# Setup transfers spread over three issuing engines, and W turned by pass-through products

## What was changed

ScalarE issues three transfers in place of fifteen. GpSimd issues the ids, the scales and the bias column over its software queue, SyncE the adapter's two matrices between the pieces of W. `turn_w` is given `is_transpose=True`. Four things move with that: the turn of the adapter's B from ahead of the third piece of W to behind the fourth, its eviction to two pieces later, the copy of the adapter's A two pieces later and the mask behind the last piece, and the first `cond_y` one piece later.

```diff
--- before.py
+++ after.py
@@ -346,14 +346,18 @@
                              ).then_inc(w_in[jc], 16)
 
             load_codes(0)
-            load_w(0)
-            load_w(1)
+            for jc in range(3):
+                load_w(jc)
+            sp.dma_start(ad_braw[:, :], ad_b.rearrange("n r d -> (n r) d")).then_inc(ad_b_in, 16)
+            load_w(3)
+            sp.dma_start(ad_araw.rearrange("p (n q) r -> p n (q r)", n=NAD),
+                         ad_a.rearrange("n (p q) r -> p n (q r)", p=P)).then_inc(ad_a_in, 16)
+            load_w(4)
+            load_codes(1)
+            load_w(5)
             load_x(0)
-            for jc in range(2, 5):
-                load_w(jc)
-            load_codes(1)
-            for jc in range(5, DC):
-                load_w(jc)
+            load_w(6)
+            load_w(7)
             load_x(1)
             start_out(0)
 
@@ -371,13 +375,20 @@
 
         @block.gpsimd
         def _(pool):
-            pool.memset(cond_bd[:, :, :], 0.0).then_inc(bd_zeroed, 1)
             pool.memset(ident[:, :], 0.0).then_inc(ident_ready, 1)
             pool.wait_ge(ident_ready, 1)
             pool.affine_select(out=ident[:, :], in_=ident[:, :], compare_op=ALU.not_equal, fill=1.0, base=0,
                                pattern=[[-1, P]], channel_multiplier=1).then_inc(ident_ready, 1)
             pool.iota(part_i[:, :], pattern=[[0, 1]], base=0, channel_multiplier=1).then_inc(part_ready, 1)
             pool.memset(one[:, :], 1.0).then_inc(consts_ready, 1)
+            pool.memset(cond_bd[:, :, :], 0.0).then_inc(bd_zeroed, 1)
+            pool.dma_start(cond_ids[:, :], cond_id.rearrange("(a s) -> a s", a=1)).then_inc(ids_in, 16)
+            pool.dma_start(ad_ids[:, :], adapter_id.partition_broadcast(P)).then_inc(ad_ids_in, 16)
+            for kind, src in enumerate((gate_scales, up_scales)):
+                pool.dma_start(gu_scales[:, 0:FULL, kind, :],
+                               src[0:FULL * P, :].rearrange("(c p) b -> p c b", p=P)).then_inc(gu_scales_in, 16)
+                pool.dma_start(gu_scales[kind * REM:(kind + 1) * REM, FULL, 0, :], src[FULL * P:HID, :]
+                               ).then_inc(gu_scales_in, 16)
 
             def load_conds(t):
                 slot = t % CR
@@ -437,6 +448,10 @@
             pool.wait_ge(bd_zeroed, 1)
             for t in range(CR):
                 load_conds(t)
+            pool.dma_start(bias_c[:, :], bias0.rearrange("(q p) -> p q", p=P),
+                           allow_slow_non_contiguous=True).then_inc(bias_in, 16)
+            pool.dma_start(d_scales[:, :, :], down_scales.rearrange("(t p) b -> p t b", p=P)
+                           ).then_inc(d_scales_in, 16)
             pool.wait_ge(consts_ready, 1)
             for t in range(NT):
                 if t > 0:
@@ -477,21 +492,6 @@
             act.dma_start(lb, lora_b.rearrange("n (p q) r -> p n (q r)", p=P)).then_inc(lora_in, 16)
             act.dma_start(lw[:, :], lora_w.partition_broadcast(P)).then_inc(lora_in, 16)
             act.dma_start(la[:, :], lora_a.rearrange("n r d -> (n r) d")).then_inc(lora_in, 16)
-            act.dma_start(cond_ids[:, :], cond_id.rearrange("(a s) -> a s", a=1)).then_inc(ids_in, 16)
-            act.dma_start(ad_braw[:, :], ad_b.rearrange("n r d -> (n r) d")).then_inc(ad_b_in, 16)
-            for kind, src in enumerate((gate_scales, up_scales)):
-                act.dma_start(gu_scales[:, 0:FULL, kind, :],
-                              src[0:FULL * P, :].rearrange("(c p) b -> p c b", p=P)).then_inc(gu_scales_in, 16)
-                act.dma_start(gu_scales[kind * REM:(kind + 1) * REM, FULL, 0, :], src[FULL * P:HID, :]
-                              ).then_inc(gu_scales_in, 16)
-            act.dma_start(ad_araw.rearrange("p (n q) r -> p n (q r)", n=NAD),
-                          ad_a.rearrange("n (p q) r -> p n (q r)", p=P)).then_inc(ad_a_in, 16)
-            act.dma_start(ad_ids[:, :], adapter_id.partition_broadcast(P)).then_inc(ad_ids_in, 16)
-            act.dma_start(bias_c[:, :], bias0.rearrange("(q p) -> p q", p=P),
-                          allow_slow_non_contiguous=True).then_inc(bias_in, 16)
-            act.dma_start(d_scales[:, :, :], down_scales.rearrange("(t p) b -> p t b", p=P)
-                          ).then_inc(d_scales_in, 16)
-
             def line(n, k):
                 if n >= NU:
                     return
@@ -566,7 +566,7 @@
                 some_lines(at, 2 if jc < 4 else 1)
                 at += 2 if jc < 4 else 1
                 evac_w(jc)
-                if jc == 2:
+                if jc == 4:
                     act.wait_ge(setup_t, 2)
                     act.wait_ge(ad_at_ready, 1)
                     act.activation(ad_bt[:, :, :].rearrange("p q t -> p (q t)"), ps_t[:, :], ACT.Copy
@@ -738,18 +738,18 @@
                 some_steps(at, 2 if jc < 2 else 1)
                 at += 2 if jc < 2 else 1
                 low_w(jc)
-                if jc == 1:
+                if jc == 3:
                     dve.wait_ge(ad_a_in, 16)
                     dve.tensor_copy(ad_at[:, :, :, :], ad_araw.rearrange("p n (q r) -> p q n r", q=DC)
                                     ).then_inc(ad_at_ready, 1)
-                    dve.wait_ge(part_ready, 1)
-                    dve.tensor_scalar(part_ad[:, :], part_i[:, :], RANK.bit_length() - 1, None, ALU.logical_shift_right
-                                      ).then_inc(mask_step, 1)
-                    dve.wait_ge(mask_step, 1)
-                    dve.tensor_copy(part_f[:, :], part_ad[:, :]).then_inc(mask_step, 1)
-                    dve.wait_ge(mask_step, 2)
-                    dve.wait_ge(ad_ids_in, 16)
-                    dve.tensor_scalar(mask[:, :], ad_ids[:, :], part_f[:, 0:1], None, ALU.is_equal).then_inc(mask_step, 1)
+            dve.wait_ge(part_ready, 1)
+            dve.tensor_scalar(part_ad[:, :], part_i[:, :], RANK.bit_length() - 1, None, ALU.logical_shift_right
+                              ).then_inc(mask_step, 1)
+            dve.wait_ge(mask_step, 1)
+            dve.tensor_copy(part_f[:, :], part_ad[:, :]).then_inc(mask_step, 1)
+            dve.wait_ge(mask_step, 2)
+            dve.wait_ge(ad_ids_in, 16)
+            dve.tensor_scalar(mask[:, :], ad_ids[:, :], part_f[:, 0:1], None, ALU.is_equal).then_inc(mask_step, 1)
             assert at == STEPS_SETUP
             low_y(0, 0)
             low_y(0, 1)
@@ -824,7 +824,7 @@
                 wait(pe, we_lo_ready, jc - 1)
                 for q in range(DC):
                     pe.matmul(ps_w[jc % 2][:, q * P:(q + 1) * P], w_stage[jc][:, q, :], ident[:, :],
-                              start=q % 4 == 0, stop=False)
+                              start=q % 4 == 0, stop=False, is_transpose=True)
 
             def add_lora(jc):
                 for h in range(2):
@@ -904,14 +904,15 @@
             pe.wait_ge(setup_evac, 1)
             add_lora(0)
             add_lora(1)
-            pe.wait_ge(ad_b_in, 16)
-            for q in range(DC):
-                ins = pe.transpose(ps_t[:, q * P:(q + 1) * P], ad_braw[:, q * P:(q + 1) * P], ident[:, :])
-            ins.then_inc(setup_t, 1)
             for jc in range(2, DC):
                 turn_w(jc)
                 add_lora(jc)
-                if jc == DC - 3:
+                if jc == 3:
+                    pe.wait_ge(ad_b_in, 16)
+                    for q in range(DC):
+                        ins = pe.transpose(ps_t[:, q * P:(q + 1) * P], ad_braw[:, q * P:(q + 1) * P], ident[:, :])
+                    ins.then_inc(setup_t, 1)
+                if jc == DC - 2:
                     cond_y(0)
             pe.wait_ge(setup_evac, 2)
             pe.wait_ge(ad_at_ready, 1)
```

## What the kernel has to compute

```python
# block 1: conditional channel mixing, then a linear layer with a low-rank addition
y  = einsum('bct,bcd->bdt', x, cond_w[itok_B_0_15])          # 64 x 64 per sample
h  = einsum('bsd,nrd->nbsr', y, lora_A)                       # n = 8, r = 16
x1 = x + y @ W.T + bias + einsum('nbsr,nor->bso', h, lora_B * (2 * lora_weights))
# block 2: a rank-16 adapter chosen per sample, then a gated FFN with 4-bit codes
z  = (x1 @ B[itok_B_3_7].T) @ A[itok_B_3_7].T
Wg, Wu, Wd = (NF4[codes] * scales for gate, up, down)         # 2752 hidden, blocks of 64
out = x1 + (silu(z @ Wg.T) * (z @ Wu.T)) @ Wd.T
```

## The kernel as it stood

| | before |
|---|---|
| median of three runs | 1138.74 us |
| the profiled execution's own time | 1141.51 us |
| its span | 1139.8 us |
| PE busy | 1049.5 us (92%) |
| DVE busy | 815.0 us (72%) |
| ACT busy | 803.3 us (70%) |
| POOL busy | 206.9 us (18%) |
| mean granted TensorE clock | 0.973 of full speed |

### Its profile

The page is one execution under the profiler, slowest core; times in us unless marked ns, Lnnn a source line. Parts: engine busy times, 40 slices in busy tenths (PEclk is TensorE's granted clock), DMA queues, the critical chain, the costliest instruction groups (busy, mean ns, idle before and its releaser), DMA issues.

```text
span 1139.8 us, 14701 instructions
## 1 busy us (share of the span) xinstructions
PE 1049.5 (92%) x5448; PEld 876.0 (77%) x5448; DVE 815.0 (72%) x814; ACT 803.3 (70%) x960; POOL 206.9 (18%) x277
## 2 busy tenths in 40 slices
PE   2789999999999876899999999999999999999995
PEld 2478988888888664777788888788878877787773
DVE  0677878787878788888887888878887888611110
ACT  0767767777777688878887888888888888622231
POOL 2002131323111211212122121111112211111110
PEclk9799999999999988999999999999999999999998
DMA  9515427245433367545545555554554555344444
GB/s 262 149 56 142 120 71 188 80 113 150 94 77 74 61 128 126 106 90 105 96 106 90 103 100 114 95 107 93 111 101 94 101 94 102 56 74 74 74 74 74
DMA packets 69353, 117.64 MB, mean 103 GB/s; under 512 B 12834, under 2 KB 45090, under 8 KB 69282
## 3 DMA queue, kind: packets, MB, share of 16 engines
q0 software_dynamic: 17152, 59.25, 33.3%
q1 hardware_dynamic: 41824, 54.79, 16.0%
q10 hardware_dynamic: 10306, 2.65, 1.1%
HBM read 57.96 MB, written 67.11 MB: 110 GB/s over the span
## 4 chain that ended last, share of the span: by engine, by line
PE 42%; DVE 27%; ACT 16%; issue 11%; ACTq 3%; DVEq 0%; POOL 0%
DVE val L666 16%; PE ps_z L851 10%; PE ps_z L971 8%; ACT ring L506 8%; PE ps_y L971 6%; DVE val L668 6%; PE ps_gu L955 4%; PE ps_gu L893 3%; ACT inter L605 3%; PE ps_t L885 2%; PE ps_y L840 2%; PE ps_t L893 2%; PE ps_gu L868 2%; ACTq L485 2%; ACT staged L619 1%
## 5 line engine op out<-in xcount | busy, mean ns | idle before, releaser
L506 ACT ACTIVATE ring<-codes 128x1024 f32<-128x1024 int32 x455 | 457.8, 1055 | 117.8 <-DVE val L666 114.5
L666 DVE TENSOR_TENSOR val<-val,ring 128x1024 f32<-128x1024 f32 x260 | 318.5, 1225 | 17.1 <-issue 0.2
L668 DVE SCALAR_TENSOR_TENSOR val<-ring,val 128x1024 f32<-128x1024 f32 x195 | 238.6, 1224 | 28.5 <-ACT ring L506 20.7
L786 DVE TENSOR_TENSOR inter<-ps_gu,inter 128x512 f32<-128x512 f32 x88 | 60.8, 691 | 160.8 <-ACT inter L605 160.6
L463 POOL DMA_DIRECT2D out<-staged x96 | 83.2, 869 | 398.7 <-ACT staged L619 397.9
L851 PE MATMUL ps_z<-we_hi,y_hi 128*128 128x512 f32 x256 | 105.1, 411 | 3.1 <-DVE y_lo L711 3.1
L605 ACT ACTIVATE inter<-ps_gu 128x512 f32<-128x512 f32 x88 | 51.6, 587 | 79.9 <-PE ps_gu L955 79.9
L851 PE MATMUL ps_z<-we_hi,y_lo 128*128 128x512 f32 x256 | 100.6, 393 | 0.0
L851 PE MATMUL ps_z<-we_lo,y_hi 128*128 128x512 f32 x256 | 100.4, 392 | 0.0
L971 PE MATMUL ps_y<-wd_late_hi,in_hi 128*128 128x512 f32 (+1 forms) x256 | 82.1, 402 | 4.4 <-DVE in_lo L792 4.4
L406 POOL TENSOR_TENSOR st_hi<-ga_f,one 128x128 fp32r<-128x128 f32 x42 | 27.1, 646 | 316.4 <-ACT ga_f L541 316.2
(11 more groups left out here) (101 smaller groups left out, 1842.9 us busy)
## 6 DMA issues: line engine op xcount, KB each, us to landing
out<-staged POOLq DMA_DIRECT2D x96, 512.0 KB, 5.4
codes<-in_L_ffn_gate_codes SPq DMA_DIRECT2D x21, 512.0 KB, 3.8
codes<-in_L_ffn_up_codes SPq DMA_DIRECT2D x21, 512.0 KB, 3.7
codes<-in_L_ffn_down_codes SPq DMA_DIRECT2D x21, 512.0 KB, 4.1
xs<-in_x SPq DMA_DIRECT2D x16, 512.0 KB, 3.7
out<-in_L_ffn_bias SPq DMA_DIRECT2D x4, 2048.0 KB, 13.8
out<-xs POOLq DMA_DIRECT2D x16, 512.0 KB, 5.6
w_stage<-in_L_ffn_W SPq DMA_DIRECT2D x8, 512.0 KB, 11.4
```

The costliest lines, as they stand in the source:

```text
L506: act.activation(ring[:, (k - 1) % RING, :], codes[:, n % 2, :], ACT.Identity, bias=offset, scale=slope).then_inc(lines, 1)
L666: ins = dve.tensor_tensor(v, v, line, pick)
L668: ins = dve.scalar_tensor_tensor(out=v, in0=line, scalar=add, in1=v, op0=ALU.add, op1=pick)
L786: dve.tensor_tensor(inter[0:rows, q % 2, :], ps_u[0:rows, :], inter[0:rows, q % 2, :], ALU.mult).then_inc(inter_ready, 1)
```

## On the chip

The kernel now needs 1.7% less time.

The changed kernel takes 1121.81 us (median of four runs, 1119.32 to 1122.79), the kernel before on the same chip 1140.5 us (1137.9 to 1142.72): a ratio of 0.9834 with a 95% interval of 0.9803 to 0.9864, 18.7 us by the medians. The prediction was 1119 us.

A forecast was written before the change was run, and what follows sets the result against it. The prediction took ScalarE's queue, issuing fifteen transfers before it computes, as the bound. It summed 1138.7 - 23 (phase A sooner) + 3 (GpSimd's scales and TensorE's clock) to about 1119 us, between 1110 and 1132.

The forecast's parts named there:

- The main cause: ScalarE's queue: fifteen transfers before computing, first large scales transfer holding it 11.45 us; with three left, free after about 4 us.
- The first low-rank product: TensorE in setup: inputs at 11.77 us, some 2 us scaling, turns, 2 us eviction; start near 18 us, 18 us earlier.
- From there to phase A: Setup after the first low-rank product: 33.15 us before, less 5.5 us for turns; phase A near 45.5 us, 23 us sooner.
- The pass-through turns: TensorE's turns of W: 0.87 us in place of 1.79 us; six still to come give 6 x 0.92 = 5.5 us.
- GpSimd's scales: Large scales transfers at some 5 ns a row, issued by about 30 us; 3 us allowed for VectorE's wait and TensorE's lower clock.
- the forecast's strongest way to a slower kernel: GpSimd's scales at 9 ns a row or worse land beyond 60 us; time near 1146 us; chance of slower 0.05.
- The sum: Whole kernel: 1138.7 - 23 + 3, about 1119 us, with the setup saving reaching the end through phases A and B.

## Afterwards

### Why the prediction was right in size, and where a step failed

**The main cause.** ScalarE's issue of 13 transfers had kept it from its first activation until 30.94 us; with three it starts at 5.19 us. This is shown: with the changed kernel's transfers left in place and ScalarE alone held until 30.03 us, the time was 1136.24 us, a ratio of 0.9987 to the kernel before, where the change without the hold has 0.9834. Putting the gate and up scales back on ScalarE's queue cost 7.1 us of the gain (1128.87 us); moving only them off it in the kernel before brought 12 us (1127.49 us).

The prediction had this cause, but misread two things about it. It counted fifteen transfers. And it laid the 11.45 us on the first large scales transfer, where the row is that of the remainder of 64 rows (4 KB) behind it: the large one was issued in 0.51 us. With the gate and up scales moved away, the issue of the adapter ids grew from 2.73 to 6.87 us and ScalarE still started only at 18.55 us. So the queue as a whole holds ScalarE; what its issues wait for, no row shows. The Trainium skill, DMA: Bandwidth & Descriptors, section "Issuing engines are not separate DMA queues", says that spreading transfers over engines saves only the time of issuing them. The traces agree: the first 40 us moved 269 GB/s before and 260 GB/s after, while ScalarE's issues took 28.4 us together before and 1.5 us after.

**The first low-rank product** was put near 18 us, from the arrival of its inputs and the steps behind it. It came at 17.12 us (35.87 us before), with the inputs there at 10.25 us in place of the 11.77 us assumed. This step held.

**From there to phase A** the prediction took the 33.15 us of before less 5.5 us for six shorter turns of W, 27.7 us. It took 32.0 us. This is the step that failed: it carried over a stretch in which all inputs had long landed into one in which they are still arriving. The codes of the second unit stand behind the fifth piece of W in both orders, now with the adapter's two matrices ahead of them as well. They landed at 28.1 us in place of 25.4 us, but ScalarE wanted them at 23.8 us in place of 44.35 us: it waited 4.35 us, to 28.16 us, and the fifth turn waited with it. Of the 4.3 us lost, 1.8 us are the fifth turn and its low-rank product running slowly behind that wait (4.37 us in place of 2.59 us). Loaded two pieces earlier, the codes left 27.7 us, the length that had been predicted; that kernel took 1118.24 us, though its interval overlaps with the changed kernel's.

**The pass-through turns** (the transpose mode that the diff switches on for W) were taken to bring 5.5 us. In the kernel before, alone, they brought 4.5 us (1133.99 against 1138.47 us). In the changed kernel, turns by products took 1122.63 us against 1121.81 us, a difference that the intervals don't tell from none. There the wait for the codes covers the first four turns, and a lower granted clock takes back part of the rest: 0.79 over the 8 us around the fifth turn, behind 2.79 us of idle time, where the product turns kept 1.00. So the worth of the pass-through turns depends on what else is late.

**GpSimd's scales** were given 3 us, together with the clock, by some 5 ns a row. They held up no step: the issue took 1.49 us for 2688 rows, the data landed 9.5 us later, and the step that needs them had no wait at 31.3 us. The 5 ns a row stood on no row of a trace, and the 9 ns a row behind the forecast's strongest way to a slower kernel came from loads of 64 rows (561 ns); the measured issue is 0.55 ns a row, so both prices were wrong. The Trainium skill, DMA: Bandwidth & Descriptors, section "Anatomy of one DMA — SWDGE (gpsimd) path", says that many descriptors can be emitted before their cost shows; the 1.49 us, against 0.59 us for a transfer of 64 rows, agree.

**The sum** thus came out right in part by two errors that met: 3 us allowed for scales and clock, of which the scales cost nothing, and 4.3 us lost to the codes, which were given nothing, and to the clock behind them. Phase A starts 19.9 us earlier, against 20 us in the sum. Its first 24 products took 8.59 us in place of 7.16 us, at a granted clock of 0.65 over the 9 us around them, behind 3.58 us of idle time. That leaves 18.5 us, and 18.7 us was measured by the medians. In the two traces this lead stands unchanged until 377 us; behind that GpSimd's stores show it at 17.4 us (at 394 us), then at 18.0 us, and at 19.5 us by the end. Why it moves there stays open, so that the sum meets the medians this closely is luck. That the saving in setup reaches the end held in all eight kernels profiled: the span less phase A's start was 1069.5 to 1071.8 us.

**Open.** The kernel with ScalarE held and the one with only the pass-through turns start phase A 1.0 us apart (63.90 and 62.91 us) and differ by 2.2 us in the medians. Their profiled spans differ by 0.8 us, so the rest may be scatter: the runs of one kernel lie 3 us and more apart. ScalarE's start itself varies: with the same thirteen transfers on its queue it came at 30.94 us in the profiled run before and at 29.34 us in that of the kernel with only the pass-through turns. The profiled run before is a long one too (1141.51 us, where fourteen later runs of that kernel have a median of 1138.47 us), so 19.9 us between the two starts of phase A is probably more than usual runs have.

### What to carry to other kernels

An engine that computes should not stand behind its own transfers: read from the timeline when its first activation comes, which issue lasts longest, and what stands ahead of it in the queue. When a stage is moved ahead, list the inputs it needs by their new time of need and order the loads by that; a stretch measured when everything had landed is only a lower bound for one in which it is still arriving.

### What the runs showed of the hardware

The scales cost very differently by queue. Answers on the transfers of the first 75 us, the scales' rows of before and then of after (KB each, us from issue to landing):

```profile
gu_scales<-in_L_ffn_gate_scales ACTq DMA_DIRECT2D x1, 168.0 KB, 16.2
gu_scales<-in_L_ffn_up_scales ACTq DMA_DIRECT2D x1, 168.0 KB, 12.3
gu_scales<-in_L_ffn_gate_scales ACTq DMA_DIRECT2D x1, 4.0 KB, 17.3
```

```profile
gu_scales<-in_L_ffn_gate_scales POOLq DMA_DIRECT2D x1, 168.0 KB, 9.5
gu_scales<-in_L_ffn_up_scales POOLq DMA_DIRECT2D x1, 168.0 KB, 9.7
```

In ScalarE's hardware queue the large transfers were issued in 0.51 and 0.63 us, but the 4 KB remainder behind each took 11.45 and 6.66 us to issue; in GpSimd's software queue the large ones took 1.49 us each and the remainders 0.61 us. So the hold showed at the transfer behind the large one and not at its own issue. Over those 75 us the packets under 512 bytes fell from 8386 to 800, while the software queue showed 608 packets (0.68 MB) for all its transfers, though the two large ones alone have 5376 rows of 64 bytes: by these counts it moved several rows in a packet.

A turn of eight float32 blocks took 0.87 us passed through and 1.79 us as products, at a granted clock of 1.00 in both (products 50 to 60 us before, pass-through turns 36 to 46 us after). The Trainium skill, TensorE: Matmul & The Clock Gate, section "Terms", calls the transpose mode four times faster for float32; this trace shows 2.05 times, and the measurement decides.
